# Staging tiles for q and k, weight low halves on GpSimd, and VectorE's probability sums in the unit of their exponentials

## What was changed

For every head but the first of a batch, ScalarE writes the high halves of q and k in one instruction of 128 partitions to the first half of the tile `rs` (before: two of 64 partitions, straight to their places), and VectorE writes the low halves in one instruction to its second half (before: two of 64 partitions). Six DMAs of 128 KB for each of the 4 column blocks carry them to `q_hh`, `k_hl`, `k_h1` and `q_lm`; before, two DMAs made the duplicates in `q_hh` and `k_h1`. TensorE waits for all of them (`spread_in`) before its first maxima scores of the next head. The low halves of the weights of q, k and v are subtracted on GpSimd, and no longer on VectorE. VectorE adds the probabilities of unit u in unit u, and no longer those of unit u - 1; in a unit with a fold, both adds come ahead of taking the fold, where before one came ahead of it and one behind it.

```diff
         self.units = self.h * UNITS
+        self.staged = b * (HEADS - 1) + p * 2 + odd
         self.mx = b * BATCH_MX + p * (2 * SLOT_MX) + (PRO_MX + odd * SLOT_MX)
...
         on_st = [rs[:, 0, :], rs[:, 1, :]]
+        qk_h, qk_l = rs[:, 0, :].bitcast(F32R), rs[:, 1, :].bitcast(F32R)
         wo_raw = vt[:, :].rearrange("p (k w) -> p k w", w=W)
...
         qk_full, qk_hi, qk_lo, dup_in = sem("qk_full"), sem("qk_hi"), sem("qk_lo"), sem("dup_in")
+        spread_in = sem("spread_in")
         v_full, vt_ready, turn_full, v_hi, v_lo = sem("v_full"), sem("vt_ready"), sem("turn_full"), sem("v_hi"), sem("v_lo")
...
                 sp.dma_start(k_h1[s][0:DH, w].bitcast(F32), k_hl[s][0:DH, w].bitcast(F32)).then_inc(dup_in, 16)
...
+            def distribute(h, s, t):
...
+                w = slice(t * W, (t + 1) * W)
+                sp.wait_ge(qk_hi, h * NT + t + 1)
+                sp.dma_start(q_hh[s][0:DH, w].bitcast(F32), rs[0:DH, 0, :]).then_inc(spread_in, 16)
+                sp.dma_start(q_hh[s][DH:P, w].bitcast(F32), rs[0:DH, 0, :]).then_inc(spread_in, 16)
+                sp.dma_start(k_hl[s][0:DH, w].bitcast(F32), rs[DH:P, 0, :]).then_inc(spread_in, 16)
+                sp.dma_start(k_h1[s][0:DH, w].bitcast(F32), rs[DH:P, 0, :]).then_inc(spread_in, 16)
+                sp.wait_ge(qk_lo, h * NT + t + 1)
+                sp.dma_start(q_lm[s][0:DH, w].bitcast(F32), rs[0:DH, 1, :]).then_inc(spread_in, 16)
+                sp.dma_start(k_hl[s][DH:P, w].bitcast(F32), rs[DH:P, 1, :]).then_inc(spread_in, 16)
...
                 if t is not None and slot.has_next:
-                    duplicate(slot.h + 1, 1 - s, t)
+                    distribute(slot.h + 1, 1 - s, t)
                 if u in NM_TURN:
...
+            def split_qk(h):
+                pool.wait_ge(wq_hi, h + 1)
+                nc.gpsimd.tensor_tensor(wq_l[:, :, :], wq_raw[:, :, :], wq_h[:, :, :], ALU.subtract).then_inc(wq_lo, 1)
...
+            def split_v(pair):
+                pool.wait_ge(wv_hi, pair + 1)
+                nc.gpsimd.tensor_tensor(wv_l[:, :, :], wv_raw[:, :, :], wv_h[:, :, :], ALU.subtract).then_inc(wv_lo, 1)
...
             def unit(slot, u):
+                if u == SPLIT_QK and slot.has_pair:
+                    split_qk(slot.h + 2)
+                if u == SPLIT_V and slot.has_pair and not slot.odd:
+                    split_v(slot.pair + 1)
                 pool.wait_ge(ph_ready, slot.units + (u + 1))
...
                 sum_squares(b, 0, 3)
-                for t in range(1, NT):
+                split_qk(b * HEADS)
+                add_x(b, 1)
+                split_v(b * (HEADS // 2))
+                for t in range(2, NT):
                     add_x(b, t)
...
                     nc.gpsimd.tensor_tensor(q_lm[s][DH:P, :], zeros, zeros, ALU.add).then_inc(rows_set, 1)
+                split_qk(b * HEADS + 1)
                 for slot, u in opening(b):
...
+            def qk_halves_staged(slot, t):
...
+                act.wait_ge(pv_done, slot.units)
+                act.wait_ge(spread_in, slot.staged * (96 * NT) + 96 * t)
+                act.wait_ge(qk_full, slot.h * NT + (NT + t + 1))
+                nc.scalar.activation(qk_h, ps[:, BANK_PROJ, :], ACT.Identity, bias=b_qk[:, :]).then_inc(qk_hi, 1)
...
             def v_rows(pair, t, bank=BANK_PROJ):
...
                 if t is not None and slot.has_next:
-                    qk_halves(slot.h + 1, 1 - s, t, slot.units)
+                    qk_halves_staged(slot, t)
                 t = ended(V_PROJ[s], u)
...
         def _(dve):
-            def split_qk(h):
-                dve.wait_ge(wq_hi, h + 1)
-                nc.vector.tensor_tensor(wq_l[:, :, :], wq_raw[:, :, :], wq_h[:, :, :], ALU.subtract).then_inc(wq_lo, 1)
...
-            def split_v(pair):
-                dve.wait_ge(wv_hi, pair + 1)
-                nc.vector.tensor_tensor(wv_l[:, :, :], wv_raw[:, :, :], wv_h[:, :, :], ALU.subtract).then_inc(wv_lo, 1)
...
             def qk_remainders(h, s, t, bank=BANK_PROJ):
...
                                                in1=k_hl[s][0:DH, w], op0=ALU.add, op1=ALU.subtract).then_inc(qk_lo, 1)
...
+            def qk_remainders_staged(slot, t):
...
+                dve.wait_ge(qk_hi, slot.h * NT + (NT + t + 1))
+                nc.vector.scalar_tensor_tensor(out=qk_l, in0=ps[:, BANK_PROJ, :], scalar=b_qk[:, :], in1=rs[:, 0, :],
+                                               op0=ALU.add, op1=ALU.subtract).then_inc(qk_lo, 1)
...
                 if t is not None and slot.has_next:
-                    qk_remainders(slot.h + 1, 1 - s, t)
+                    qk_remainders_staged(slot, t)
                 if u - 1 in V_TURN[slot.odd] and slot.has_next:
                     v_remainders(slot.h + 1, 1 - s, V_TURN[slot.odd][u - 1])
-                if u == SPLIT_QK and slot.has_pair:
-                    split_qk(slot.h + 2)
-                if u == SPLIT_V and slot.has_pair and not slot.odd:
-                    split_v(slot.pair + 1)
...
                 steps = max_steps(slot, u)
+                folds = u in FOLD and not (slot.first and u == LAG)
                 for i in range(2):
-                    if u or not slot.first:
-                        sum_block(slot, u - 1, i)
-                    if i == 0 and u in FOLD and not (slot.first and u == LAG):
+                    if i == 0 or not folds:
+                        sum_block(slot, u, i)
+                    if i == 0 and folds:
+                        sum_block(slot, u, 1)
                         q = FOLD[u]
...
                 layer_scale(b, 0, 2)
-                split_qk(b * HEADS)
                 layer_norm(b, 0, 2)
...
                 layer_norm(b, 0, 3)
-                split_v(b * (HEADS // 2))
                 xn_lo(b, 1)
...
                         v_remainders(b * HEADS, 0, PRO_TURN[n - 2], bank=PRO_TURN[n - 2])
-                split_qk(b * HEADS + 1)
                 for slot, u in opening(b):
...
-                for i in range(2):
-                    sum_block(Slot(b + 1, 0, 0), -1, i)
                 output_norm(b, 2)
...
                 i, kc = divmod(step, NT)
-                if step == 0 and q == 0:
-                    pe.wait_ge(dup_in, h * (32 * NT) + 32 * NT)
-                    pe.wait_ge(qk_lo, h * NT + NT)
                 pe.wait_ge(mx_free[n % 2], half + n // 2)
...
                         pe.wait_ge(o_ready, slot.h * NT + (FOLD[u] + 1))
+                    if ahead and q == 0 and step == 0:
+                        pe.wait_ge(spread_in, (slot.staged + 1) * (96 * NT))
                     scores_for_max(slot.h + ahead, s ^ ahead, q, step, slot.mx_half, 2 * u + i)
...
                 pe.wait_ge(vt_ready, b * (HEADS // 2 * NT) + 2)
+                pe.wait_ge(dup_in, (b + 1) * (32 * NT))
+                pe.wait_ge(qk_lo, b * (HEADS * NT) + NT)
                 for n in range(PRO_MX):
...
                         turn_v(b * HEADS, b * (HEADS // 2), PRO_TURN[n], bank=PRO_TURN[n])
```

## The computation

```python
x = x + layer(_gn(x), w_qkv, b_qkv, w_out, b_out, gamma1, beta1, gamma2, beta2)   # x: (4, 512, 64, 32)

xn = _layernorm(xp, gamma1, beta1)
q, k, v = split(xn @ w_qkv + b_qkv)          # each (b, 2048, 512), then 8 heads of 64
scores = einsum('bhqd,bhkd->bhqk', q, k) * scale
attn = softmax(scores, axis=-1)
o = einsum('bhqk,bhkd->bhqd', attn, v)
o = _layernorm(o, gamma2, beta2)
o = o @ w_out + b_out + xn
```

## Baseline

| | |
|---|---|
| time, median of 3 (lowest to highest) | 4140.76 us (4140.37 to 4144.19) |
| the profiled execution: its time, its span | 4139.46 us, 4137.7 us |
| granted TensorE clock, mean | 0.968 |
| TensorE matmul busy | 3747.4 us (91%) |
| VectorE busy | 3409.5 us (82%) |
| ScalarE busy | 2716.1 us (66%) |
| GpSimd busy | 2645.9 us (64%) |

### One profiled run, no edit

The page is one execution under the profiler, slowest core; times in us unless marked ns, Lnnn a source line. Parts: engine busy times, 40 slices in busy tenths (PEclk is TensorE's granted clock), DMA queues, the critical chain, the costliest instruction groups (busy, mean ns, idle before and its releaser), DMA issues. The chain is left out here.

```text
span 4137.7 us, 65030 instructions
## 1 busy us (share of the span) xinstructions
PE 3747.4 (91%) x16432; PEld 2860.6 (69%) x16432; DVE 3409.5 (82%) x5614; ACT 2716.1 (66%) x3973; POOL 2645.9 (64%) x1100
## 2 busy tenths in 40 slices
PE   5999999998899999998879999999888999999988
PEld 3677777766567776776657777777665777777766
DVE  6888878888788888888878888788887888888895
ACT  2676767776367677777627767677753776767774
POOL 4666766774466666667446666676735766766772
PEclk8999999999899999999989999999998999999999
DMA  2101001011300101002230010100222101010012
GB/s 94 24 19 22 18 14 21 16 56 69 113 19 19 22 19 21 17 16 63 70 102 20 19 21 19 22 18 16 61 82 90 20 19 22 18 22 19 16 59 72
DMA packets 245789, 151.76 MB, mean 37 GB/s; under 512 B 183952, under 2 KB 200336, under 8 KB 243344
## 3 DMA queue, kind: packets, MB, share of 16 engines
q1 hardware_dynamic: 245392, 147.18, 13.5%
HBM read 65.05 MB, written 48.23 MB: 27 GB/s over the span
## 5 line engine op out<-in xcount | busy, mean ns | idle before, releaser
L411 POOL TENSOR_TENSOR pl<-probs,ph 128x1024 fp32r<-128x1024 f32 x1024 | 2448.7, 2394 | 1141.7 <-ACT ph L526 1136.7
L522 ACT ACTIVATE probs<-ps 128x512 f32<-128x512 f32 x2048 | 1112.6, 595 | 818.9 <-DVE ps L691 669.4
L669 DVE TENSOR_REDUCE nm<-ps 128x1 f32<-128x512 f32 x2048 | 1397.5, 684 | 299.5 <-PE ps L995 291.4
L526 ACT ACTIVATE ph<-probs 128x1024 fp32r<-128x1024 f32 x1024 | 1085.8, 1060 | 65.0 <-PE ps L1025 31.9
L1024 PE MATMUL ps<-ph,v_hl 128*128 128x512 f32 x2048 | 847.2, 414 | 87.0 <-ACT ot L498 44.9
L995 PE MATMUL ps<-k_hl,q_hh 128*128 128x512 f32 x2048 | 737.2, 423 | 138.2 <-DVE nm L669 110.3
L1043 PE MATMUL ps<-q_hh,k_hl 128*128 128x512 f32 x2048 | 819.3, 400 | 34.7 <-issue 30.2
L1025 PE MATMUL ps<-pl,v_hl 128*128 128x512 f32 x2048 | 812.4, 397 | 0.0
L1044 PE MATMUL ps<-q_lm,k_h 128*128 128x512 f32 x2048 | 811.9, 396 | 0.0
L687 DVE TENSOR_TENSOR ps<-ps,probs 128x512 f32<-128x512 f32 x896 | 620.0, 692 | 34.6 <-ACT probs L522 16.0
L995 PEld LDWEIGHTS ps<-k_hl,q_hh 128*128 128x128 f32 x2048 | 378.4, 190 | 363.4 <-DVE nm L669 252.5
(11 more groups left out here) (103 smaller groups left out, 3168.0 us busy)
## 6 DMA issues: line engine op xcount, KB each, us to landing
xb<-in_x_dram SPq DMA_DIRECT2D x16, 1024.0 KB, 8.0
z_scratch<-xb SPq DMA_DIRECT2D x16, 1024.0 KB, 4.6
q_hh<-q_hh SPq DMA_DIRECT2D x128, 128.0 KB, 2.2
k_h<-k_hl SPq DMA_DIRECT2D x128, 128.0 KB, 2.3
vt<-z_scratch SPq DMA_DIRECT2D x64, 256.0 KB, 3.0
out_dram<-vt SPq DMA_DIRECT2D x64, 256.0 KB, 3.1
o_scratch<-o_st SPq DMA_DIRECT2D x112, 128.0 KB, 2.0
ob<-o_scratch SPq DMA_DIRECT2D x16, 896.0 KB, 7.9
```

The source lines that it names most:

```text
L411: nc.gpsimd.tensor_tensor(pl[:, u % 2, :], probs[:, u % 2, :], ph[:, u % 2, :], ALU.subtract).then_inc(pl_ready, 1)
L522: e = nc.scalar.activation(probs[:, u % 2, i * W:(i + 1) * W], ps[:, BANK_S[(2 * u + i + 64 * s) % 3], :], ACT.Exp, scale=SCALE).then_inc( ...
L526: nc.scalar.activation(ph[:, u % 2, :], probs[:, u % 2, :], ACT.Copy).then_inc(ph_ready, 1)
L669: nc.vector.tensor_reduce(nm4[:, q % 2, i, kc:kc + 1], ps[:, BANK_MX[n % 2], :], op=ALU.max, axis=AX.X, negate=True).then_inc(mx_free[n % ...
```

## Expected

TensorE was taken as nearly the limit, with VectorE's backlog reaching it in two ways through 225 us of gaps. Recovering about 60% gave 4141 - 130 = 4011 us; predicted 4010 us, between 3925 and 4100 us.

## Timing with the edit

Run time went down by 4.6%.

| | before | after |
|---|---|---|
| time, median | 4142.48 us (4140.37 to 4144.57, 4 runs) | 3950.18 us (3947.13 to 3951.51, 4 runs) |
| ratio, with its 95% interval | | 0.9535 (0.9518 to 0.9551) |
| span of the profiled execution | 4137.7 us | 3945.4 us |
| granted TensorE clock, mean | 0.968 | 0.964 |
| TensorE matmul busy | 3747.4 us (91%) | 3655.5 us (93%) |

A forecast was written before the change was run, and what follows sets the result against it.

The forecast's parts named there:

- TensorE is nearly the limit, and waits ahead of two kinds of matmul: Attention stretches: TensorE 187.1 of 200 us busy; gaps before maxima scores 138.2 us, before probabilities times v 87.0 us.
- 60% of these 225 us come back, 130 us: TensorE's gaps before the two kinds of matmul: about 60% of 225 us recovered, 130 us.
- VectorE is relieved by some 225 us, 139 of them busy time and 85 ahead of the folds: VectorE: subtractions removed save 139 us over 28 heads; second adds ahead of folds fill 85 us of waits for TensorE.
- ScalarE's earlier release is slack, worth only what it gives TensorE: ScalarE before its exponentials: buffer reused a unit sooner ends most of a 669.4 us wait; no separate gain given.
- a subtraction of 64 partitions costs its 0.757 us: VectorE, q and k: four of eight 64-partition subtractions per head removed, each saving 0.757 us.
- the subtractions added on GpSimd and the four more DMAs per block stay off the path: GpSimd, idle a third of the time, and DMAs landing units ahead of use: added work should stay off the path.
- The way to a slower kernel: VectorE's adds await same-unit exponentials, delaying maxima scores 0.05 to 0.1 us over 1024 units; near 4190 us, slower 0.08.

The follow-up runs named there:

- the staging put back: Changed kernel with q and k written straight to their places by four 64-partition instructions and two DMAs per block, as before; 4012.65 us.

## Review

### Why the prediction had the direction right and the gain a third too small

The prediction was 4010 us, 131 us less than the kernel before; measured were 3950.18 us, 192.3 us less, within the range of 3925 to 4100.

**The main cause.** Two things made the kernel faster. The larger is that VectorE's adds in their own unit give ScalarE its buffer of probabilities back one unit sooner: with nothing changed but ScalarE waiting one unit longer for the adds, the kernel took 4026.42 us, 76.2 us more, of the 83.3 us that putting the adds back costs altogether (4033.52 us). The other is that the two subtractions of q and k on two halves of the partitions became one: with both subtractions put back, on ScalarE the two high halves too and the data written straight to their places, the kernel took 4012.65 us, 62.5 us more, and VectorE's part alone explains that (below). The weight subtractions on GpSimd gave 11.2 us (3961.37 us with them back on VectorE), hardly more than the uncertainty of about 7 us of each run. The three sum to 157.0 us; the other 35.3 us belong to no single part. They appear only when several parts are missing at once; which of them act together was not tried, so the cause of these 35.3 us stays open.

**Step: TensorE is nearly the limit, and waits ahead of two kinds of matmul.** Right. The prediction added up the idle time ahead of the maxima scores (138.2 us) and ahead of probabilities times v (87.0 us), 225 us, and these were the two places where the time came from. Two runs even part them: ScalarE's buffer released a unit later raises only the idle time of the weight loads ahead of probabilities times v, from 201.5 to 295.6 us, and the 64-partition instructions put back only that ahead of the maxima scores, from 231.3 to 298.0 us.

**Step: 60% of these 225 us come back, 130 us.** This is the term that was mis-sized: the gain was 192.3 us. The 60% was a judgement with no row behind it, and its base was the wrong row. Of the 225.2 us of matmul idle time 106.0 came back (87.0 to 58.4 and 138.2 to 60.8), 47%, less than assumed. But TensorE's busy time fell too, by 91.9 us (3747.4 to 3655.5), with the same 16432 matmuls at the same clock: in this profile a matmul lasts about 0.4 us while in a dense stretch the next starts 0.23 us later. Three matmuls in the kernel before (start and duration in us):

```profile
554.63 0.39 PE L1044 MATMUL ps<-q_lm,k_h 128*128 128x512 f32 x1
554.86 0.39 PE L1043 MATMUL ps<-q_hh,k_hl 128*128 128x512 f32 x1
555.09 0.39 PE L1044 MATMUL ps<-q_lm,k_h 128*128 128x512 f32 x1
```

So a wait of up to about 0.17 us behind each one counts as busy. Busy and idle time make up the span: the 91.9 us and 100.4 us less of idle time of all kinds are the 192.3 us. The weight loads, which last 0.19 us, show it at once: their idle time ahead of the same two kinds of matmul fell by 225.5 us, and was 658.3 us before. The Trainium skill says as much in Perfetto Trace Analysis, Identifying the Most-Contended Engine: matmul busy time is a bad measure of distance to the limit, and the matmul operations done against the peak, or the busy share of the weight loads, are to be taken instead. This trace agrees: the same work in 4.65% less time should raise a fair busy share by 4.9%, and that of the weight loads rose by 5.6% (69.1% to 73.0% of the span), that of the matmuls only by 2.3% (90.6% to 92.7%).

**Step: VectorE is relieved by some 225 us, 139 of them busy time and 85 ahead of the folds.** Both were put somewhat low, and what they are worth was the larger miss. VectorE's busy time fell by 159.9 us (3409.5 to 3249.6), and its wait for folds by 126.8 us (200.0 to 73.2), of which the order at the folds is 89.9 (below). But VectorE's microseconds have no common price. Ahead of the folds 90 us were worth 9.7 us of the kernel: with only the order at the folds put back, the wait rose from 73.2 to 163.1 us and the kernel took 3959.88 us. The weight subtractions, 57.8 us when put back, were worth 11.2 us. The subtractions of q and k were worth 62.5 us; each block's pair held VectorE 1.02 us longer than the single one, 114 us for 112 blocks.

**Step: ScalarE's earlier release is slack, worth only what it gives TensorE.** True as it was put, and ScalarE's wait for the adds all but ended (669.4 us before; of the 464.6 us left in front of the exponentials 425.0 now end with TensorE's scores). But no price was given to it, and it was the dearest part: 76.2 us. How the release reaches TensorE can be followed in the trace before (timeline, ScalarE, VectorE, GpSimd and the weight loads; start and duration in us):

```profile
555.49 0.69 DVE L691 TENSOR_TENSOR ps<-ps,probs 128x512 f32<-128x512 f32 x1
...
555.74 2.41 POOL L411 TENSOR_TENSOR pl<-probs,ph 128x1024 fp32r<-128x1024 f32 x1 [0.33 <-ACT ph L526]
...
556.35 1.09 ACT L522 ACTIVATE probs<-ps 128x512 f32<-128x512 f32 x2 [0.42 <-DVE ps L691]
...
557.47 1.06 ACT L526 ACTIVATE ph<-probs 128x1024 fp32r<-128x1024 f32 x1
...
558.20 0.19 PEld L1024 LDWEIGHTS ps<-ph,v_hl 128*128 128x128 f32 x1 [0.38 <-POOL pl L411]
...
558.61 2.39 POOL L411 TENSOR_TENSOR pl<-probs,ph 128x1024 fp32r<-128x1024 f32 x1 [0.46 <-ACT ph L526]
...
561.05 0.19 PEld L1024 LDWEIGHTS ps<-ph,v_hl 128*128 128x128 f32 x1 [0.26 <-POOL pl L411]
```

The add ends at 556.18, ScalarE starts its exponentials 0.17 us later and its rounding at 557.47, GpSimd starts on that unit at 558.61 and needs 2.4 us, and the weight load at 561.05 has waited for it. (The row of GpSimd at 555.74 and the load at 558.20, which waited for it, belong to the unit before.) The adds stand in VectorE's order between reductions that wait for TensorE's maxima scores, so by this reading a late TensorE came back to itself around a ring. With the release a unit sooner the ring has slack: the loads' wait for GpSimd fell from 141.9 to 76.5 us, and with the release alone put a unit later it rose to 137.8 us.

**Step: a subtraction of 64 partitions costs its 0.757 us.** It costs more: 1.02 us (2.27 us from the first subtraction to the reduction with two of them, 1.25 us with one). In the changed kernel the single subtraction takes 0.66 us from its start to the next one's, because VectorE's instructions overlap by some hundredths to a tenth of a microsecond; an instruction that starts at partition 64 gives up this overlap with the one before it, and so do the two instructions behind it. An added subtraction on partitions 0 to 63 made the kernel 22.7 us slower, the same one on partitions 64 to 127 62.8 us, as much as putting all the 64-partition instructions back; an added 64-partition instruction on ScalarE, alone or with it, changed nothing (3948.87 us, and 4012.65 us with both). So neither ScalarE's saved 98.1 us of busy time nor where the halves are written counts. Per block the cost in VectorE's starts rose from 0.66 us for the instruction on the lower half (1.91 us from the staged subtraction to the reduction, against 1.25 us without it) to 1.03 us (2.28 us). The loss rises 2.8 times for 1.6 times the cost; a first part that falls into slack would do that, but this was not tried by itself. The step from one to the other fits: 112 times 0.37 us is 41 us of VectorE's time, and the kernel took 40.1 us more. The Trainium skill describes this in VectorE: DVE Perf Modes, Two Vector instructions with no wait between them: by its model, an instruction starts only when all earlier ones have finished if an input starts in another quadrant of 32 partitions than the last input from the same memory (SBUF or PSUM), or its output in another than the last output to the same memory. By that, the add is held by its inputs, and the reduction, which writes to SBUF, by the partition of the extra instruction's output there. The timeline with the extra instruction on partitions 64 to 127 agrees with it: that instruction and the two behind it each start only after the one before has ended, by 0.02 to 0.03 us, while on partitions 0 to 63 each starts 0.07 to 0.09 us before that.

**Step: the subtractions added on GpSimd and the four more DMAs per block stay off the path.** Right as far as it shows: in the whole span TensorE's weight loads waited 5.9 us for GpSimd's low halves of the weights. With the changed kernel's DMAs kept and an extra 64-partition instruction on both engines the kernel took 4012.65 us, the same as with the two pairs of 64-partition instructions and the two DMAs per block of before put back.

**The way to a slower kernel.** The prediction feared that adds waiting for the exponentials of their own unit would hold back the reductions. The wait exists (65.4 and 11.8 us ahead of the two kinds of first add), but little of it is seen in front of the maxima scores: their weight loads idled 219.4 us with the adds back a unit behind and 231.3 us with the adds in step. With ScalarE's buffer released equally late, the kernel with the adds in their own unit took 4026.42 us and the one with them a unit behind, at the folds too, 4033.52 us. So the wait was not the way to a slower kernel; its price by itself is not shown.

### What to carry to other kernels

Ask of each buffer which instruction gives it back, and how far in its engine's order that instruction stands behind others that wait: here moving the release by a unit was worth 76.2 us with no instruction added or taken away, as much as all the work taken off VectorE (62.5 and 11.2 us). Look for TensorE's headroom in the idle time of its weight loads, which also shows the short gaps that the matmuls' busy time hides, rather than in the matmul rows alone; here 225.5 of 658.3 us came back, so not all of it is to be counted on. An instruction on VectorE that started at partition 64 among others at partition 0 cost its own time, its overlap with the one before it and that of the two behind it; price such a one from starts, not from durations.

### What the runs showed of the hardware

- VectorE: a 64-partition scalar_tensor_tensor of 512 elements lasts 0.73 us on partitions 0 to 63 and 0.76 us on 64 to 127, and one of 128 partitions 0.74 us; but the three instructions from the staged subtraction to the start of the reduction behind them span 1.91 us with the lower half and 2.28 us with the upper.
- The same 128x512 subtraction of the weights, both inputs in SBUF, took 1771 to 1793 ns on VectorE in the kernel before, and with the subtractions put back into the changed kernel 1470 ns for q and k and 674 ns for v. These means mix two kinds, and the two traces part them by what GpSimd did meanwhile: of the 96 subtractions the 28 that ran beside a GpSimd instruction for 0.52 us or less took 0.67 to 0.68 us each, the 68 that ran beside one for 1.02 us or more took 1.39 to 2.84 us. The Trainium skill (GPSIMD Engine Reference, Specifications) says that the SBUF interfaces are shared and that VectorE instructions with two SBUF inputs contend with GpSimd. These traces agree, though no run changed GpSimd's work alone. On GpSimd these subtractions took 1290 and 1401 ns.
- Four more DMAs for each of 112 blocks, 58.8 MB in all, cost nothing that can be seen: they land in 2.3 to 2.4 us, and the kernel with these DMAs and the extra instructions on both engines took the same 4012.65 us as the one with the staging put back, which does without them.
